# Graph layer kernel: the first pair's rows gathered from x and projected edge by edge

## What was changed

The 14 tiles of the first pass are gathered from the rows of x (with the node's number a in column 160) into a buffer `raw` of their own. TensorE turns each tile and multiplies it with the projection, ScalarE copies it back scaled by a, and the first pass's products read `raw`. The gathers of the second pass go to `gathered` and wait for no products. The memset of `acc_k` is split between GpSimd and VectorE, the zeroing of `sums_ps` moves from VectorE to ScalarE, and the loads of indices, edges and attributes for the second pass are put in another order.

```diff
+    raw = sb("raw", [P, SLOTS * (FEAT + 1)])[:, :].rearrange("p (j c) -> p j c", c=FEAT + 1)
+    raw_t = [sb(f"raw_t{i}", [P, (BATCH + 1) * P]) for i in range(2)]
...
+    RAW_SPLIT = [*range(0, SLOTS, BATCH), SLOTS]
...
         def _(sp):
...
+                to_next_pass(False)
+                sp.reg_mov(index_reg, pair_reg)
+                following = pair_of(sp, index_reg)
                 to_next_pass(False)
                 after = pair_of(sp, pair_reg)
+                for q in range(len(INDEX_COLS)):
+                    for j in range(*INDEX_COLS[q]):
+                        sp.wait_ge(s_gather[j], 16)
+                    load_index(q, following)
                 for half in range(len(HALVES)):
-                    edges_of_next(1, half, after)
-                load_next(1, False)
+                    edges_of_next(1, half, following)
+                sp.wait_ge(s_attr_ps, 2)
+                sp.dma_start(attr[:, :], attr_d[:, bass.ds(following * PAIR_ATTR, PAIR_ATTR)]).then_inc(s_attr, 16)
+                for half in range(len(HALVES)):
+                    edges_of_next(2, half, after)
...
         def _(pool):
...
-            pool.memset(acc_k[:, :], 0.0).then_inc(s_zeroed, 1)
+            pool.memset(acc_k[:, 2 * NN:], 0.0).then_inc(s_zeroed, 1)
+            for g in range(NG):
+                if g % 2 == 0:
+                    pool.wait_ge(s_index[g // 2], 16)
+                for j in slots_of(g, False):
+                    col = j - INDEX_COLS[g // 2][0]
+                    pool.indirect_dma_start(
+                        out=raw[:, j, :], out_offset=None, in_=rows_d,
+                        in_offset=bass.IndirectOffsetOnAxis(ap=index[g // 2][:, col:col + 1], axis=0))\
+                        .then_inc(s_gather[j], 16)
 
-            def gather_pair(it, final):
+            def gather_pair(it, final, second=False):
...
-                    pool.wait_ge(s_prod, it * NG + (g + 1))
+                    if not second:
+                        pool.wait_ge(s_prod, it * NG + (g + 1))
...
-                pool.reg_mov(reg, 1)
-                gather_pair(0, False)
+                pool.reg_mov(reg, 2)
+                gather_pair(1, False, True)
                 pool.wait_ge(s_ctl, 1)
-                with pool.Fori(1, iterations(pool)):
+                with pool.Fori(2, iterations(pool)):
...
         def _(act):
...
+            def copy_raw(i):
+                act.wait_ge(s_raw_turned, i + 1)
+                n = RAW_SPLIT[i + 1] - RAW_SPLIT[i]
+                one, two = raw_banks(i)
+                to = raw_t[i % 2]
+                nc.scalar.activation(to[:, 0:n * P], one[:, 0:n * P], ACT.Copy).then_inc(s_raw_copied, 1)
+                nc.scalar.activation(to[0:n * V_CH, BATCH * P:], two[0:n * V_CH, 0:P], ACT.Copy).then_inc(s_raw_copied, 1)
+
+            def finish_raw(i):
+                act.wait_ge(s_raw_mm, i + 1)
+                for k, j in enumerate(range(*RAW_SPLIT[i:i + 2])):
+                    nc.scalar.activation(raw[:, j, 0:FEAT], raw_result(i, k), ACT.Copy, scale=raw[:, j, FEAT:FEAT + 1])\
+                      .then_inc(s_raw, 1)
+
+            copy_raw(0)
             act.wait_ge(s_const, 1)
             act.wait_ge(s_spans, 1)
...
-            act.wait_ge(s_h_sb, 2 * BATCHES)
-            for half in (0, 1):
-                lay_attributes(0, half)
+            finish_raw(0)
+            lay_attributes(0, 0)
+            copy_raw(1)
+            finish_raw(1)
             silu(0, 0, True)
+            copy_raw(2)
             silu(0, 1, True)
-
-            act.wait_ge(s_weights[2], 16)
+            finish_raw(2)
+            copy_raw(3)
+            finish_raw(3)
+            act.wait_ge(s_raw, SLOTS)
+            lay_attributes(0, 1)
...
         def _(dve):
...
+            nc.vector.memset(acc_k[:, 0:2 * NN], 0.0).then_inc(s_zeroed, 1)
...
         def _(pe):
...
+            def turn_raw(i):
+                one, two = raw_banks(i)
+                if i >= 2:
+                    pe.wait_ge(s_raw, RAW_SPLIT[i - 1])
+                for k, j in enumerate(range(*RAW_SPLIT[i:i + 2])):
+                    pe.wait_ge(s_gather[j], 16)
+                    nc.tensor.transpose(one[:, k * P:(k + 1) * P], raw[:, j, 0:P], ident[:, :])
+                for k, j in enumerate(range(*RAW_SPLIT[i:i + 2])):
+                    last = nc.tensor.matmul(two[k * V_CH:(k + 1) * V_CH, 0:P], raw[:, j, P:FEAT], ident[:, :],
+                                            start=True, stop=True)
+                last.then_inc(s_raw_turned, 1)
+
+            def multiply_raw(i):
+                n = RAW_SPLIT[i + 1] - RAW_SPLIT[i]
+                pe.wait_ge(s_lin1, 6)
+                pe.wait_ge(s_raw_copied, 2 * (i + 1))
+                of = raw_t[i % 2]
+                for k in range(n):
+                    to = raw_result(i, k)
+                    turned_x = of[:, k * P:(k + 1) * P]
+                    nc.tensor.matmul(to[:, 0:S_CH], turned_x, w_of((0, P), C_R1, S_CH), start=True, stop=True)
+                    nc.tensor.matmul(to[:, S_CH:], turned_x, w_of((0, P), C_R1 + S_CH, R2_COLS), start=True, stop=False)
+                    last = nc.tensor.matmul(to[:, S_CH:], of[0:n * V_CH, BATCH * P:],
+                                            w_of((0, n * V_CH), C_R2 + k * R2_COLS, R2_COLS), start=False, stop=True)
+                last.then_inc(s_raw_mm, 1)
 
             pe.wait_ge(s_h_sb, 2 * BATCHES)
+            pe.wait_ge(s_const, 1)
+            turn_raw(0)
+            multiply_raw(0)
             pe.wait_ge(s_diag, 1)
             nc.tensor.matmul(turned[:, 0:2 * n_units], ones[0:n_units, :], diag[:, :], start=True, stop=True)\
               .then_inc(s_unit_rows, 1)
+            turn_raw(1)
+            multiply_raw(1)
             hidden_half(0, 0, True)
+            turn_raw(2)
             hidden_half(0, 1, True)
+            multiply_raw(2)
             mlp_pair(0, 0)
+            turn_raw(3)
+            multiply_raw(3)
```

More of the change, by code:

```diff
@@ L89 @@
 C_PB = C_PA + P
-C_W1 = C_PB + P
+C_R1 = C_PB + P
+C_R2 = C_R1 + FEAT
+R2_COLS = 3 * V_CH
+C_W1 = C_R2 + BATCH * R2_COLS
 C_W2 = C_W1 + P
@@ L270, in build @@
     assert BATCH * V_CH == P and pairs > 3
-    WEIGHT_SPLIT = (0, C_W1, C_OUT, W_PACK)
-    s_weights = [sem(f"{what}_weights_loaded") for what in ("projection", "mlp", "output")]
+    WEIGHT_SPLIT = (0, C_R1, C_W1, C_OUT, W_PACK)
+    s_weights = [sem(f"{what}_weights_loaded") for what in ("projection", "first_rows", "mlp", "output")]
     s_nodes = sem("node_attr_loaded")
@@ L287, in build @@
     s_lin1 = sem("lin1_scaled")
+    s_raw_turned = sem("first_rows_transposed")
+    s_raw_copied = sem("first_rows_transposed_copied")
+    s_raw_mm = sem("first_rows_multiplied")
+    s_raw = sem("first_rows_ready")
     s_out_w = sem("output_weights_scaled")
@@ L371, in build, with raw_banks, raw_result @@
     WARM_UP = 10
+    RAW_SPLIT = [*range(0, SLOTS, BATCH), SLOTS]
+    def raw_banks(i):
+        return banks[2 + 2 * (i % 2):4 + 2 * (i % 2)]
+    def raw_result(i, k):
+        one, two = raw_banks(i)
+        return two[:, P + k * FEAT:P + (k + 1) * FEAT] if k < 2 else one[:, (k - 2) * FEAT:(k - 1) * FEAT]
     def table_banks(k):
@@ L412, in _ @@
                 load_x(k)
+            load_weights(1)
             for k in range(BATCHES):
@@ L417, in _ @@
                 sp.dma_start(table.rearrange("(p i) c -> p i c", p=P)[:, a:b, :], h_all[:, a:b, :]).then_inc(s_table, 16)
-            load_weights(1)
+            load_weights(2)
             load_edges(0, 0)
@@ L421, in _ @@
             load_edges(1, 0)
-            sp.wait_ge(s_zeroed, 3)
+            sp.wait_ge(s_zeroed, 4)
             sp.dma_start(xb, xb_d).then_inc(s_xb, 16)
-            load_weights(2)
+            load_weights(3)
             sp.dma_start(end_xa[:, :], xa_d[:, (LIMIT - 1) * P:NN]).then_inc(s_end_xa, 16)
@@ L577, in _ @@
                     act.dma_start(dst_units[:, :], dst_units_d).then_inc(s_dstu, 16)
+                    act.wait_ge(s_weights[1], 16)
+                    scale((0, S_CH), C_R1, FEAT, 1 / math.sqrt(S_CH)).then_inc(s_lin1, 1)
+                    scale((S_CH, P), C_R1, FEAT, 1 / math.sqrt(V_CH)).then_inc(s_lin1, 1)
+                    scale((0, P), C_R2, BATCH * R2_COLS, 1 / math.sqrt(V_CH)).then_inc(s_lin1, 1)
                 nc.scalar.activation(acc_c[:, c * NN:(c + 1) * NN].rearrange("p (i c) -> p i c", c=P), zeros, ACT.Copy,
@@ L602, in _ @@
             nc.scalar.activation(diag[:, n_units:], eye, ACT.Copy, scale=passes[0:n_units, 0:1]).then_inc(s_diag, 1)
-            act.wait_ge(s_h_sb, 2 * BATCHES)
-            for half in (0, 1):
-                lay_attributes(0, half)
+            finish_raw(0)
+            lay_attributes(0, 0)
+            copy_raw(1)
+            finish_raw(1)
             silu(0, 0, True)
+            copy_raw(2)
             silu(0, 1, True)
-            act.wait_ge(s_weights[2], 16)
+            finish_raw(2)
[3 more added lines that the diff above has]
```

(60 more changed lines are left out.)

## The computation

```python
h_s = s @ lin1_ws * a / sqrt(64)                 # s: 64 scalar channels of x, a: one number per node
h_v = einsum('nci,cd->ndi', v, lin1_wv) * a / sqrt(32)   # v: 32 vectors of 3 components
w  = silu(edge_scalars @ fc_w1 / 8) @ fc_w2 / 8  # five sets of weights per edge
es, ev = h_s[edge_src], h_v[edge_src]            # rows of the projected table, gathered by source
m  = products of w, es, ev and edge_attr         # m_s1, m_s2, m_v1, m_v2, m_v3
agg = segment_sum(m, edge_dst) / 4
o   = agg @ lin2 (scalars and vectors) * a
y   = gates and silu of (x @ sc * a + o)
out = layernorm(x + y)
```

## Where the time went without the edit

| what | value |
| --- | --- |
| median of 3 runs | 1045.19 us (1043.43 to 1047.64) |
| the profiled execution: time, span | 1042.95 us, 1041.0 us |
| PE busy | 888.3 us (85%) |
| DVE busy | 768.9 us (74%) |
| ACT busy | 430.6 us (41%) |
| POOL busy | 775.1 us (74%) |
| mean granted TensorE clock | 0.992 |

### One profiled run, no edit

One profiled execution on the slowest core, in us unless ns is written; L12 is line 12 of the kernel. 1 busy time (PEld: TensorE's weight loads), 2 busy tenths in 40 slices (PEclk: granted clock), 3 DMA queues, 4 the chain that ended last, 5 costly groups with the idle time before them and its releaser, 6 DMA issues.

```text
span 1041.0 us, 36853 instructions
## 1 busy us (share of the span) xinstructions
PE 888.3 (85%) x10504; PEld 585.8 (56%) x10504; DVE 768.9 (74%) x2273; ACT 430.6 (41%) x1288; POOL 775.1 (74%) x826
## 2 busy tenths in 40 slices
PE   6889888888888888888888888888888888888887
PEld 5566655555555555555555555555555555555554
DVE  5768777777777777777777777777777777777776
ACT  4434444434343434343434343434343434343433
POOL 7777777777777777777777777777777777777773
PEclk8999999999999999999999999999999999999999
DMA  9444444444444444444444444444444444444442
GB/s 278 128 117 97 117 102 113 101 113 100 115 101 115 100 113 101 115 98 109 105 110 105 110 105 109 104 110 103 113 102 112 101 114 102 114 101 112 102 112 53
DMA packets 126264, 115.33 MB, mean 111 GB/s; under 512 B 59874, under 2 KB 103852, under 8 KB 126220
## 3 DMA queue, kind: packets, MB, share of 16 engines
q0 software_dynamic: 38688, 66.08, 26.3%
q1 hardware_dynamic: 61356, 34.95, 13.2%
q10 hardware_dynamic: 26208, 14.16, 4.6%
HBM read 108.18 MB, written 6.92 MB: 111 GB/s over the span
## 4 chain that ended last, share of the span: by engine, by line
POOL 37%; issue 35%; DMA 13%; DVE 6%; PE 3%; DVEq 2%; ACT 1%; POOLq 1%; ACTq 1%; SPq 0%
POOL arena L535 36%; DMA arena<-h_table,index 11%; DVE arena L889 4%; PE bank L1184 1%; DVE arena L880 1%; DMA index<-src_dram 1%; PE bank L1225 1%; DMA xa_t<-xa_dram 1%; POOL acc_k L522 1%; PE bank L1158 1%; DVEq L345 1%; POOLq L531 0%; ACT newton L678 0%; DVEq L364 0%; DVE newton L973 0%
## 5 line engine op out<-in xcount | busy, mean ns | idle before, releaser
L535 POOL DMA_INDIRECT arena<-h_table,index x806 | 762.4, 946 | 250.2 <-issue 223.4
L1184 PE MATMUL bank<-arena,selector 128*32 128x192 f32 (+2 forms) x6448 | 371.8, 331 | 131.9 <-DVE arena L889 131.9
L1184 PEld LDWEIGHTS bank<-arena,selector 128*32 128x32 f32 x6448 | 221.7, 109 | 218.1 <-DVE arena L889 181.4
L889 DVE TENSOR_TENSOR arena<-bank,arena 128x288 f32<-128x288 f32 x806 | 331.6, 447 | 0.0
L880 DVE TENSOR_TENSOR arena<-bank,arena 128x256 f32<-128x256 f32 x461 | 179.5, 389 | 204.9 <-DMA arena<-h_table,index 183.1
L1158 PE MATMUL bank<-weights,hidden 64*128 64x224 f32 x1614 | 217.4, 380 | 0.3 <-issue 0.3
L1158 PEld LDWEIGHTS bank<-weights,hidden 64*128 64x128 f32 x1614 | 136.9, 187 | 108.1 <-issue 70.0
L917 DVE TENSOR_TENSOR selector<-arena,bank 128x1024 f32<-128x1024 f32 x116 | 126.0, 1086 | 15.9 <-issue 4.9
L1142 PE MATMUL bank<-edges,weights 128*128 128x512 f32 x232 | 120.8, 603 | 2.3 <-DMA edges<-edges_dram 2.3
L587 ACT ACTIVATE hidden<-bank 128x512 f32<-128x512 f32 x116 | 63.0, 544 | 136.2 <-PE bank L1142 74.2
L636 ACT ACTIVATE acc_t<-acc_k 128x512 f32 (+1 forms) x57 | 36.0, 631 | 174.7 <-DVE acc_c L938 161.6
(11 more groups left out here) (107 smaller groups left out, 504.7 us busy)
## 6 DMA issues: line engine op xcount, KB each, us to landing
edges<-edges_dram SPq DMA_DIRECT2D x59, 256.0 KB
arena<-h_table,index POOLq DMA_INDIRECT x806
edges<-edges_dram SPq DMA_DIRECT2D x59, 192.0 KB
rows_in<-rows_dram ACTq DMA_DIRECT2D x57, 80.5 KB
out_dram<-normed ACTq DMA_DIRECT2D x57, 80.0 KB
xa_t<-xa_dram ACTq DMA_DIRECT2D x57, 64.0 KB
index<-src_dram SPq DMA_DIRECT2D x171, 2.0 KB
h_table<-arena SPq DMA_DIRECT2D x6, 320.0 KB, 3.3
```

What stands on the lines that cost most here:

```text
L535: pool.indirect_dma_start(out=gathered[:, j, :], out_offset=None, in_=table, in_offset=bass.IndirectOffsetOnAxis(ap=index[g // 2][:, col:c ...
L889: last = nc.vector.tensor_tensor(bass.AP(arena, products_at + (2 * g + k) * PROD, [[ARENA, P], [KIND_STEP, 3], [V_CH, 3], [1, V_CH]]), kin ...
L1184: last = nc.tensor.matmul(sums_ps[ab][c * WINDOW:(c + 1) * WINDOW, to:to + count * length], selector[:, j * P + c * WINDOW:j * P + (c + 1) ...
```

## A guess before measuring

Gathers on GpSimd were taken to bound the kernel. The first pass 8 us later would move pass 2's gathers from 53.7 to near 59.3 us and the end by 5.6 us, giving 1050.8 us, range 1045 to 1057.

## On the chip

The kernel now needs 1.6% more time.

| | before | with the change |
| --- | --- | --- |
| median | 1045.78 us (1043.43 to 1047.64, 4 runs) | 1062.66 us (1060.90 to 1064.85, 4 runs) |
| ratio to before | 1 | 1.0164, 95% interval 1.0135 to 1.0193 |
| profiled execution: time, span | 1042.95, 1041.0 us | 1064.85, 1062.9 us |
| PE busy | 888.3 us | 909.0 us |
| POOL busy | 775.1 us | 772.0 us |

The kernel became slower by 1.64%, some 17 us, beyond the range of 1045 to 1057 us. The profiled execution of the change is the slowest of its four. Its 1064.85 us lie 21.9 us over the profiled execution before, while the medians differ by 17 us, so the traces show a little more delay than the medians do. Passes are numbered from 0 here.

A forecast was written before the change was run, and what follows sets the result against it.

The forecast's parts named there:

- the gathers bound the kernel: On GpSimd: 806 gathers of 946 ns each, 0.30 us between, run nearly without a stop; 14 per pass take 17.5 us.
- only the start can move the end: Last gather and a fixed tail set the end; gains lie only at the start, where GpSimd can gather 9.9 us earlier.
- pass 2's gathers hold whatever pass 0 and 1 are late: Pass 2 reuses pass 1's buffer, so passes 0 and 1 being 8 us later starts its gathers near 59.3, not 53.7 us.
- I put the first pass 8 us later: Pass 0's computation, at 31.07 us before, was to start 8 us later because of TensorE's new work.
- TensorE's added work: 14 more tiles of 512 float32 columns on TensorE, at 1.06 us per table batch of that size: 14.8 us more.
- what was to come back: Part of the added work was to fit TensorE's 8.75 us of idle time between 13.7 and 31.1 us, not filling all.
- Some comes back by a higher clock: TensorE's clock at the start, granted at 0.71 before, was to rise and return some time; no separate size given.
- at most 2.4 us could be won: Pass 2's first gather could start at 51.3 us at the earliest instead of 53.69, if computation starts as early as before.
- The load of pass 2's indices: Index load after pass 1's second products, ahead of pass 2's gathers: about 2.1 us, as that of xa_t, plus 0.3 us.
- the gathers of pass 0 and 1 run without a wait: On GpSimd, gathers of the first two passes were to run without a wait, starting from about 8.2 us.

## Review

### Why the prediction had the direction and missed the size

The kernel was forecast at 1050.8 us and took 1062.66. It became slower by 1.64% because the projection of the raw rows (those of x that pass 0 now uses) went to the front of TensorE's order and made pass 0, the first pass, start 19.65 us later in the profiled executions (its first selector matmul at 50.72 instead of 31.07 us). Pass 2 gathers into the buffer that pass 1 reads, and its indices are loaded when pass 1's products are done, so GpSimd stood still for 21.83 us and pass 2's first gather came at 73.26 instead of 53.69 us. From there on the gathers run at 1.25 us each as before, and nothing is caught up. With the projection alone left out, and the early gathers kept, the kernel took 1045.37 us, 0.2% over the kernel of before beside it (1043.42); the kernel of before with 20.8 us of matmuls on constants put on TensorE ahead of pass 0 took 1060.14 us.

- That the gathers bound the kernel and that only the start can move the end: right. In seven kernels the stretch from pass 2's first gather to the last one measured 971.4 to 973.8 us.
- That pass 2's gathers hold whatever pass 0 and 1 are late: right, in mechanism and nearly in size. Pass 0 came 19.65 us later and pass 2's gathers 19.57 us.
- The step that failed is "I put the first pass 8 us later". It measured 19.65 us. Two terms under it were off. TensorE's added work was put at 14.8 us, from a table batch at the full clock (1.06 us per 512 columns). TensorE was busy 8.62 us from 13.7 us to the first selector matmul before, and 28.30 us after: 19.7 us more. At the full clock a tile cost about what was forecast: the third batch's four tiles took 1.1 us to turn and 2.8 to multiply, 0.98 us a tile. The second batch, at the low clock, took 1.65 and 5.4 us, 1.76 us a tile. So an estimate from these rows is 13.7 us for 14 tiles at the full clock, and some 6 us for the low clock. The other term is what was to come back, 6.8 us (14.8 less 8), mainly from the 8.75 us that TensorE idled there. None did: the idle time of that stretch is 8.72 us with the change (37.02 less 28.30). The old waits were replaced by new ones, for rows that landed late (0.76, 2.20 and 0.43 us; the fourth gather, issued at 12.68 us, was waited for until 19.41 us), for ScalarE's copies (0.98, 0.97 and 0.73 us), for its activation behind a table load (0.65) and for the attributes that it lays behind the last batch (1.09); 0.91 us at the outset were for VectorE. Of the 14 us by which pass 2's first gather came later than forecast (73.26 against 59.3 us), some 11.7 are this step's; the other 2.2 are those of the index load below.
- "Some comes back by a higher clock": it went the other way. The mean granted clock from 13.7 us to the first selector matmul was 0.71 before and 0.68 after, and 0.50 from 26.9 to 37.1 us, where the second batch's multiplications took 5.4 us; those of the third, at the full clock, took 2.8. The low clock came after waits of 0.76 and 2.20 us for the first rows. The page "TensorE: Matmul & The Clock Gate" of the Trainium skill, section "HAM oscillation — how this bites in real kernels", tells of a kernel in which a wait for a DMA lets the clock fall, so that the matmuls behind it start slow. The trace agrees: behind the wait of 2.20 us a turn took 0.47 us, against 0.33 us before it. With constant matmuls in all the waits of the first two batches the ratio was 1.0124, against 1.0164, and an execution of that kernel at a mean clock of 0.998 was still 12.5 us slower than the kernel of before. So the low clock is a part of the loss and, as far as these numbers go, the smaller one. How the rest divides between columns, copies and late rows was not taken apart by a run.
- That at most 2.4 us could be won: a second term was mis-sized here, and there was next to nothing to win. The load of pass 2's indices was put at 2.1 us, after a load of another tile. In the kernel of before it was issued at 49.11 us, and the gather behind it started at 53.69, 4.6 us later and after 0.69 us of idle time instead of the usual 0.30, so by these times it waited for its indices already (the trace names no releaser of that idle time):

```profile
49.11 0.34 SPq L407 DMA_DIRECT2D index<-src_dram  x1
```

  With the change the same step took 4.4 us (68.85 to 73.26). From the end of pass 1's products (68.67 us) to that gather it was 4.6 us, against the 2.4 forecast. Without the projection, with GpSimd ahead by 8.5 us at its first gather (9.55 against 18.07 us), it took 4.3 us (50.49 to 54.82), and the kernel was no faster than before.
- That the gathers of pass 0 and 1 run without a wait: wrong, with no effect. With the change pass 1's indices were issued only at 31.73 us, because SyncE waited for values that VectorE makes from the unit-row matmul, which stood behind the first batch on TensorE, and GpSimd had a hole of 8.02 us. Without the projection they were issued at 25.01 us and landed late; the hole was 7.00 us, and the time was back all the same.

### What to carry to other kernels

A stage that starts earlier gains only as far as its buffer lets it run ahead: with one buffer, find the first wait that couples it to its consumer, and price the change by what happens to the consumer. Work put in front of the consumer on its engine is to be counted in full, at the clock granted in that stretch and with the hand-offs between engines; idle time on that engine is no credit unless the work is there, with its inputs, when the idle time is. To test such a coupling, delay the consumer alone in the old kernel: 20.8 us of matmuls on constants gave a ratio of 1.0158, against 1.0164 for the whole change.

### What the runs showed of the hardware

TensorE's clock fell here after short waits. With constants ahead of the first batch, the 128x64 multiplications took 0.41 us a pair, then TensorE waited 1.87 us for rows and 0.98 us for copies, and the same pair took 0.66 us. With constants in the other waits too, TensorE waited 1.49 us for the second batch's rows, and the pair behind it still took 0.41 us.

Index loads of 2 KB were slow to land while the large loads of the start were under way. With the unit-row matmul put ahead of the first batch they were issued from 26.48 us and let the gathers go only at 33.98 us; with the change they were issued from 31.73 us and let them go at 34.18 us. The transfers moved 172 GB/s from 26.5 to 33.9 us in the first case and 2 GB/s from 31.7 to 34.2 us in the second.
